# A decoder layer on one core: another order of set-up, padded step and second-bias matmuls, and the layer norms' scaling on GpSimd

### What is the reference?

```python
# state-space block: d_inner 256, d_state 16, d_conv 4, dt_rank 8
x_in, z = split(x @ W_in.T)
x_conv = silu(conv_b + sum_k xp[:, k:k + L] * conv_w[:, k])
dt_lo, Bm, Cm = split(x_conv @ W_xp.T, [8, 24])
dt = softplus(dt_lo @ W_dt.T + b_dt)
h = exp(dt * A) * h + dt * Bm * x_conv          # for each token and state n
y = (sum_n h * Cm + x_conv * D) * silu(z)
x = layernorm(x + y @ W_out.T)                  # (x - mean) / sqrt(var + eps)
x = layernorm(x + cross_attention(x, ctx))      # 16 heads of 8
x = layernorm(x + sum_e combine[:, e] * (gelu(x @ fc1[e].T + b1[e]) @ fc2[e].T + b2[e]))
```

### What does the change do?

In the set-up the memsets that TensorE needs come first, the tap diagonals are spread before the output bias is made, each half of the taps is awaited by itself, ScalarE's tables are loaded by activations of one column ahead of their first use, iteration 0 has its own order on ScalarE, and the split of the first expert weight moves from the first scan iteration to the end of the set-up. The step and second-bias matmuls take all 128 partitions, the added ones zeros in weights or data. The scale and shift of the three layer norms move from ScalarE to GpSimd. In the steady iteration several instructions on TensorE, ScalarE, VectorE, GpSimd and in the DMA queue change places; of that reordering only the beginning of TensorE's is shown.

```diff
@@ -134,7 +134,7 @@
         rl = probs_t[:, 0, :].rearrange("p (i t e) -> p i t e", i=4, t=NT)
         rm = probs_t[:, 1, 0:6 * NT].rearrange("p (i t) -> p i t", i=6)
         att_cols = att[:].rearrange("p t d -> p (t d)")
-        comb_t, low, c_part, dt_low = x1t[0:NEXP], att_cols[64:104], att_cols[80:96], att_cols[96:96 + DTR]
+        comb_t, low, c_part = x1t[0:NEXP], att_cols[64:104], att_cols[80:96]
         ones_row = x2t[0:1, 0:P]
 
         def pc(name, a=0, b=None, rows=P, row0=0):
@@ -142,6 +142,7 @@
             return par[row0:row0 + rows, lo + a:(hi if b is None else lo + b)]
 
         ident, neg_a = pc("ident"), pc("a_log")
+        b2_pad = pc("w_in", P, 2 * P)
         comb = pc("w_in", 0, 2 * NT * NEXP).rearrange("p (q t e) -> p q t e", q=2, t=NT)
 
 
@@ -232,6 +233,8 @@
         def a_bank(name):
             return a_ps[bank(name)]
 
+        spread_ps = [a_bank("x0"), a_ps[1 - bank("x0")]]
+
         def wait_bank_read(eng, it, name):
 
 
@@ -279,7 +282,7 @@
 
             return state[:, (S * NSTATE + n) % STATE_RING]
 
-        SETUP_DVE = 14
+        SETUP_DVE = 18
 
         block = ctx.enter_context(nc.Block())
...
@@ -323,6 +326,7 @@
 
             def store_out(O, p):
                 sp.wait_ge(ln_out[2], at(O, 4, 4))
+                sp.wait_ge(stored, at(O, 16, 0))
                 sp.dma_start(out[O], acc[:, p]).then_inc(stored, 16)
 
...
@@ -366,17 +369,15 @@
         @block.tensor
         def _(pe):
 
+            pe.wait_ge(diag_done, HALVES * NCONV)
+            pe.wait_ge(setup["dve"], 2)
+            for h in range(HALVES):
+                pe.matmul(spread_ps[h][:], ones[:].to_broadcast([P, P]), probs[:, 0, h * TOK:(h + 1) * TOK],
+                          start=True, stop=True).then_inc(spread_done, 1)
             pe.wait_ge(par_in, 16)
-            pe.wait_ge(setup["dve"], 2)
             pe.matmul(f_ps[:, 0:D], pc("bv").to_broadcast([P, P]), pc("wo"), start=True, stop=False)
             pe.matmul(f_ps[:, 0:D], ones_row, pc("bo_row", rows=1), start=False, stop=True)\
                 .then_inc(setup["pe"], 1)
-            pe.wait_ge(setup["dve"], 3)
-            pe.wait_ge(diag_done, HALVES * NCONV)
-            for h in range(HALVES):
-                pe.matmul(a_ps[h][:], ones[:].to_broadcast([P, P]), probs[:, 0, h * TOK:(h + 1) * TOK],
-                          start=True, stop=True).then_inc(spread_done, 1)
-            pe.wait_ge(setup["act"], 2)
 
             def hidden(it, c, u):
...
@@ -405,8 +406,8 @@
                 pe.wait_ge(combt_done, at(M, 1, 1))
                 pe.wait_ge(acc_done, acc_count(M, "b2"))
                 for t in range(NT):
-                    mm = pe.matmul(y_ps[:, t * P:(t + 1) * P], comb_t[:, t * P:(t + 1) * P],
-                                   pc("b2_rows", rows=NEXP), start=True, stop=True)
+                    mm = pe.matmul(y_ps[:, t * P:(t + 1) * P], x1t[:, t * P:(t + 1) * P],
+                                   b2_pad, start=True, stop=True)
                 mm.then_inc(y_filled, 1)
 
...
@@ -538,6 +539,8 @@
                 name = f"x{h}"
                 sh = NCONV - 1 - k
                 if sh == 0:
+                    if isinstance(it, int) and it == START["X"]:
+                        pe.wait_ge(taps_done, h + 1)
                     if h == 0:
                         pe.wait_ge(xt_in, at(X, 16, 16))
...
@@ -566,8 +569,8 @@
                 wait_bank_read(pe, it, f"dt{h}")
                 if h == 0:
                     pe.wait_ge(low_done, at(F, 1, 1))
-                pe.matmul(f_ps[:], pc("w_dt_rows", h * P, (h + 1) * P, DTR, 96),
-                          dt_low, start=True, stop=True).then_inc(f_filled, 1)
+                pe.matmul(f_ps[:], pc("w_dt_rows", h * P, (h + 1) * P),
+                          att_cols, start=True, stop=True).then_inc(f_filled, 1)
 
             def broadcast_b(S, q, n):
...
@@ -580,6 +583,9 @@
             def iteration(it, p):
                 c = chunks_of(it)
                 X, F, S, A, M, O = (c.get(x) for x in "XFSAMO")
+                if isinstance(it, int) and it == START["F"]:
+                    pe.wait_ge(setup["act"], 2)
+                    pe.wait_ge(setup["dve"], SETUP_DVE - 2)
                 if isinstance(it, int) and it == START["M"]:
                     pe.wait_ge(setup["dve"], SETUP_DVE)
...
@@ -602,20 +608,22 @@
                     v_proj(it, A, 0, 1)
                 if O is not None:
                     hidden(it, O, 28)
+                    project(O, 6, 0)
                     hidden(it, O, 29)
-                    project(O, 6, 0)
                 if M is not None:
                     router(it, M)
                 if O is not None:
                     hidden(it, O, 30)
-                    hidden(it, O, 31)
+                if A is not None:
+                    out_proj(it, A, p, 0)
+                if O is not None:
                     project(O, 6, 1)
                 if A is not None:
-                    out_proj(it, A, p, 0)
                     out_proj(it, A, p, 1)
                 if O is not None:
                     project(O, 6, 2)
                     project(O, 6, 3)
+                    hidden(it, O, 31)
                 if S is not None:
...
@@ -803,8 +809,6 @@
                     project(M, 5, 2)
                     project(M, 5, 3)
 
-            pe.wait_ge(setup["dve"], SETUP_DVE - 2)
-            pe.wait_ge(taps_done, HALVES)
             run(pe, iteration)
 
 
@@ -815,7 +819,8 @@
             act.activation(neg_a, pc("a_log"), ACT.Exp).then_inc(setup["act"], 1)
             act.wait_ge(setup["pe"], 1)
             act.activation(bo[:], f_ps[:, 0:D], ACT.Copy).then_inc(setup["act"], 1)
-            act.wait_ge(setup["dve"], SETUP_DVE - 2)
+            act.activation(warm[:], ones[:], ACT.Silu).then_inc(setup["act"], 1)
+            act.wait_ge(setup["dve"], SETUP_DVE - 5)
 
             def per_seq(ap):
                 return ap.rearrange("p (b t) -> p b t", b=NB)
@@ -838,12 +843,6 @@
                 act.activation(hid[:, u % HID_RING, :], h_ps[u % 2][:], ACT.Gelu_apprx_tanh,
                                bias=pc("b1", u, u + 1)).then_inc(gelu_done, 1)
 
-            def ln_scale(c, i, dst, t):
-                if t == 0:
-                    act.wait_ge(ln_const[i], at(c, 4, 4))
-                act.activation(dst[:, t, :], dst[:, t, :], ACT.Identity, scale=ln_rs[:, i, t:t + 1],
-                               bias=ln_shift[:, i, t:t + 1]).then_inc(ln_out[i], 1)
-
             def x2t_copy(M):
                 act.wait_ge(m_filled, m_count(M, "x2t"))
...
@@ -934,6 +933,10 @@
                 act.activation(ysum[:, p, h, :], xc[:, p, h, :], ACT.Copy, scale=pc("skip_d", h, h + 1))\
                     .then_inc(skip_done, 1)
 
+            def load_exp_table():
+                act.wait_ge(setup["act"], 3)
+                act.activation(warm[:], ones[:], ACT.Exp).then_inc(setup["act"], 1)
+
             def softplus_part(F, p, h, k):
 
...
@@ -956,236 +959,246 @@
                 X, F, S, A, M, O = (c.get(x) for x in "XFSAMO")
                 if isinstance(it, int) and it == START["M"]:
                     act.wait_ge(setup["dve"], SETUP_DVE)
-                if M is not None:
-                    ln_scale(M, 1, x2, 0)
-                    ln_scale(M, 1, x2, 1)
-                    ln_scale(M, 1, x2, 2)
-                    ln_scale(M, 1, x2, 3)
...
+                if isinstance(it, int) and it == 0:
+                    if F is not None:
+                        low_copy(F)
+                        load_exp_table()
+                        softplus_part(F, p, 0, 0)
+                        softplus_part(F, p, 0, 1)
+                        softplus_exp(F, p, 0)
+                        softplus_part(F, p, 1, 0)
+                        softplus_part(F, p, 1, 1)
+                        softplus_exp(F, p, 1)
+                        softplus_ln(F, p, 0)
+                        softplus_ln(F, p, 1)
+                        step_decay(F, p, 0, 0)
+                        step_decay(F, p, 0, 1)
+                        skip_term(F, A, p, 0)
+                    if X is not None:
+                        x_copy(X, 1 - p, 0)
+                    if F is not None:
+                        skip_term(F, A, p, 1)
+                        step_decay(F, p, 1, 0)
+                        step_decay(F, p, 1, 1)
+                        step_decay(F, p, 2, 0)
+                        step_decay(F, p, 2, 1)
+                    if X is not None:
+                        x_copy(X, 1 - p, 1)
+                        x_silu(X, 1 - p, 0)
+                        x_silu(X, 1 - p, 1)
+                else:
+                    if O is not None:
+                        gelu(O, 24)
+                        gelu(O, 25)
+                    if A is not None:
+                        k_part(A, 0)
+                    if M is not None:
...
@@ -1200,15 +1213,30 @@
```

(181 more changed lines are left out.)

343 lines of the change are left out of this document (205 added, 138 removed).

### What did one profiled run look like?

How to read it: one execution, slowest core, us unless ns; L and a number is a source line. 1 busy time by engine, 2 the same in 40 slices (tenths; PEclk the granted TensorE clock), 3 DMA queues, 4 the chain that set the end, 5 groups by cost and what they waited for, 6 DMA issues and landing times.

```text
span 1772.5 us, 32087 instructions
## 1 busy us (share of the span) xinstructions
PE 1613.0 (91%) x11432; PEld 1209.0 (68%) x11432; DVE 1497.4 (84%) x2280; ACT 1509.6 (85%) x2311; POOL 1345.9 (76%) x743
## 2 busy tenths in 40 slices
PE   6347689999999999999999999999999999999997
PEld 2114357777777777777777777777777777777876
DVE  3988999898989999898979999899989999994321
ACT  4555679999999999999989999999999998987652
POOL 0899979797978979796968979697878979793000
PEclk8566889999999999999999999999999999999999
DMA  4111112121211212121112112121112112110000
GB/s 166 46 56 60 54 49 61 43 61 49 63 35 61 61 49 66 44 61 50 61 37 62 60 48 68 37 66 36 58 55 61 60 44 60 49 55 1 7 1 13
DMA packets 47194, 91.88 MB, mean 52 GB/s; under 512 B 5424, under 2 KB 5424, under 8 KB 46768
## 3 DMA queue, kind: packets, MB, share of 16 engines
q1 hardware_dynamic: 47024, 89.66, 16.2%
HBM read 84.92 MB, written 4.72 MB: 51 GB/s over the span
## 4 chain that ended last, share of the span: by engine, by line
ACT 31%; PE 30%; DVE 16%; issue 14%; POOL 8%; ACTq 0%; DVEq 0%; POOLq 0%
PE y_ps L399 10%; ACT hid L838 5%; ACT decay L829 5%; DVE state L1312 5%; DVE in_ps L1305 4%; POOL state L1504 4%; ACT L838 4%; ACT L829 4%; PE a_ps L424 3%; POOL ysum L1513 3%; DVE du L1355 3%; PE h_ps L389 3%; PE a_ps L546 2%; PE h_ps L391 2%; ACT x L844 2%
## 5 line engine op out<-in xcount | busy, mean ns | idle before, releaser
L1504 POOL TENSOR_TENSOR state<-state,c_all 128x1024 f32<-128x1024 f32 x256 | 628.9, 2462 | 188.6 <-DVE state L1312 186.7
L1513 POOL TENSOR_TENSOR ysum<-ysum,state 128x1024 f32<-128x1024 f32 x256 | 615.7, 2405 | 21.7 <-POOL state L1504 0.9
L1312 DVE TENSOR_TENSOR_SCAN state<-decay,in_ps 128x1024 f32<-128x1024 f32 x256 | 584.1, 2282 | 30.6 <-ACT decay L829 10.4
L399 PEld LDWEIGHTS y_ps<-w2s,hid 128*128 128x128 f32 x4096 | 491.2, 192 | 59.6 <-issue 36.6
L399 PE MATMUL y_ps<-w2s,hid 128*128 128x128 f32 x4096 | 515.8, 277 | 8.9 <-DVE acc L1288 8.1
L829 ACT ACTIVATE decay<-dt,par 128x504 f32<-128x504 f32 x512 | 336.4, 705 | 26.4 <-DVE state L1312 25.1
L1305 DVE TENSOR_TENSOR in_ps<-b_ps,du 128x1024 f32<-128x1024 f32 x256 | 313.2, 1224 | 36.7 <-PE b_ps L577 33.7
L838 ACT ACTIVATE hid<-h_ps,par 128x512 f32<-128x512 f32 x256 | 176.9, 691 | 79.1 <-PE h_ps L391 77.6
L577 PE MATMUL b_ps<-bc,select_r 128*128 128x512 f32 x256 | 145.3, 568 | 67.1 <-DVE in_ps L1305 59.4
L838 ACT ACTIVATE hid<-f_ps,par 128x512 f32<-128x512 f32 x256 | 177.0, 691 | 7.0 <-PE f_ps L391 6.2
L1288 DVE SCALAR_TENSOR_TENSOR acc<-y_ps,par,acc 128x128 f32<-128x128 f32 x448 | 124.5, 340 | 63.3 <-PE y_ps L399 63.3
(11 more groups left out here) (130 smaller groups left out, 2644.0 us busy)
## 6 DMA issues: line engine op xcount, KB each, us to landing
c_all<-c_rows SPq DMA_DIRECT2D x256, 256.0 KB, 3.2
xt<-x_t SPq DMA_DIRECT2D x16, 256.0 KB, 3.5
ctxs<-ctx_t SPq DMA_DIRECT2D x16, 256.0 KB, 4.0
xtok<-x_tok SPq DMA_DIRECT2D x16, 256.0 KB, 4.2
out<-acc SPq DMA_DIRECT2D x16, 256.0 KB, 3.4
hid<-w SPq DMA_DIRECT2D x1, 2048.0 KB, 9.8
w2s<-w SPq DMA_DIRECT2D x1, 2048.0 KB, 14.2
par<-params SPq DMA_DIRECT2D x1, 1005.5 KB, 5.0
```

The lines of the kernel that those rows point to most:

```text
L399: mm = pe.matmul(y_ps[:, t * P:(t + 1) * P], hid[:, u % HID_RING, t * P:(t + 1) * P], w2s[:, u * D:(u + 1) * D], start=j == 0, stop=j == H ...
L1312: dve.tensor_tensor_scan(state_of(S, n).rearrange("p h t -> p (h t)"), decay[:, n % DECAY_RING].rearrange("p h t -> p (h t)"), in_ps[:].re ...
L1504: pool.tensor_tensor(h, h, c_all[:, n % C_RING, :].unsqueeze(1).to_broadcast([P, HALVES, TOK]), ALU.mult).then_inc(prod_done, 1)
L1513: pool.tensor_tensor(ysum[:, q], ysum[:, q], state_of(S, n), ALU.add).then_inc(add_done, 1)
```

### How long did it take before?

| | before |
|---|---|
| time, median of 3 runs (lowest to highest) | 1769.87 us (1767.46 to 1773.14) |
| profiled execution: its own time | 1774.29 us |
| profiled execution: span | 1772.5 us |
| TensorE busy | 1613.0 us (91%) |
| ScalarE busy | 1509.6 us (85%) |
| VectorE busy | 1497.4 us (84%) |
| GpSimd busy | 1345.9 us (76%) |
| mean granted TensorE clock | 0.957 of full speed |

### Did it help?

The kernel now needs 2.1% more time.

The changed kernel takes 1806.43 us, the median of 5 runs (1804.69 to 1810.15), against 1769.87 us before on the same chip (1766.43 to 1773.14, 5 runs): the ratio is 1.0211, with a 95% interval of 1.0191 to 1.0231. It is slower by 36.6 us, almost exactly as much as it was forecast to be faster. The profiled execution has a span of 1808.4 us, with a mean granted TensorE clock of 0.947 (before 0.957).

What follows compares the result with a forecast made beforehand. It saw little room on any engine, TensorE busiest (486.63 of 500 us), and a chain of waits with gelu and decay on ScalarE. 1769.9 - 12 (set-up) - 25 (ScalarE) gave about 1734 us, range 1702 to 1757.

Steps and rivals of the forecast that it cites:

- a shorter set-up: Before the first scan: earlier x taps, ScalarE tables loaded ahead and the moved weight split bring that scan about 12 us earlier.
- relief of ScalarE: Steady iterations: twelve layer-norm scales leave ScalarE, 5.3 us each iteration; gain put at 2 us per iteration, about 25 us.
- the new order of instructions: Steady iteration: the new interleaving of instructions was counted as neutral, with no time given to it.
- An iteration: Steady state before the change: about 103 us by the repeating chain of waits, with gelu and decay pieces on ScalarE.
- The cost of a scale: Layer-norm scales on GpSimd: estimated 0.46 us for 128x128, 5.5 us more per iteration against 16 us idle.
- the named danger: GpSimd's scales delay products and adds that return scan buffers: 2 us more per iteration, near 1790 us; slower overall 0.08.
- The wider matmuls: Step and second-bias matmuls on TensorE: same columns, so given no gain or cost.

### Why was the prediction wrong?

The prediction said 1734 us, from a shorter set-up (12 us) and from relief of ScalarE (25 us), and counted the new order of instructions as neutral. (Its terms add up to 1732.9 us, a slip without weight.) The kernel took 1806.4 us, against 1769.9 us before.

- **Counting the new order of instructions as neutral is the step that failed.** The change moved the second of two step sums on VectorE from in front of a scan to behind it, directly before the two step products, and the first one place later too. These operations read both inputs from SBUF, and each of them that follows another waits until GpSimd's running operation, 2.6 us long, is over: the first product went from 0.66 to 2.86 us. VectorE's stretch up to the last softmax normalisation grew by 2.4 us, TensorE waited 3.5 us for it instead of 0.7 us, and behind that wait its granted clock fell to the lower level for a while (0.83 in the 10 us from its end, 1.00 before). The iteration went from 100.1 to 103.4 us. With only the old order of these four operations put back, everything else of the change kept, the kernel took 1758.2 us, 48 us less: their new order is the main cause of the loss. The same exchange made alone in the kernel before cost 61 us, part of it a wait for a broadcast that the old order filled. With the products moved apart behind two scans the changed kernel took 1746.2 us. How much of the loss comes by TensorE's wait, by its clock and by VectorE's own later work, no run separates.
- **The signs were in the trace before.** Two equal products one behind the other took 0.66 and 2.85 us in each iteration, and the page of the profile gave the pair 3% of the chain of waits. The forecast asked which engine gets more work, and not what stands beside what.
- **The set-up was sized about right.** The first scan was to come 12 us earlier; it came at 38.84 instead of 48.78 us, 9.9 us earlier. At the first sum of the second bias 7 us of it were left (267.8 against 274.8 us). With only the old order of the step sums and products put back, all the rest of the change together was worth 13.6 us (1758.2 against 1771.8 us).
- **The relief of ScalarE was real, and by itself worth nothing: this term of 25 us failed too.** The scales were to save 2 us per iteration. Put alone onto GpSimd in the kernel before, they made it slower by 0.63% (0.41 to 0.86), 11 us; ScalarE only waited longer for TensorE (27.8 instead of 17.7 us in 500 us). Work on ScalarE, and scales that stand before transposes, were read as time that relief gives back; but in the kernel before TensorE was busy for 487 of 500 us, and it and its weight loads waited for scaled tiles for 0.8 us per iteration at most. An iteration was put at about 103 us; its mean was 100.1 us.
- **The cost of a scale was right, the named danger was not it.** An estimate of 0.46 us stood against a measured 0.45 us. The strongest way to the other side, scales in front of the products and adds on GpSimd, was given an increase of 2 us per iteration; by the run with the scales alone it is 0.2 us in full flow. The time did come out longer, but in a way that the prediction did not name.
- **The wider matmuls** were given nothing, and their groups show nothing: the step matmul was busy 39.9 us before and 38.7 us after, the second-bias matmul 18.5 and 18.4 us.

### What carries over to other kernels?

Where VectorE and GpSimd both work with little break, an exchange of VectorE instructions need not be neutral; here one cost 48 us. Try to place those that read two inputs from SBUF singly, behind a long operation that reads PSUM, and not one behind the other, and keep what another engine waits for out from behind them; here that took the changed kernel from 1806.4 to 1746.2 us. Before counting relief of one engine as a gain, check in the rows which engine's wait ends last; here ScalarE, with the scales alone moved away, had 5.3 us less to do per iteration and gave none of it back.

### What did the runs show of the hardware?

- A VectorE product of 128x512 with both inputs in SBUF took 0.66 us directly behind a scan (two took 1.29 us in the set-up, with GpSimd idle) and 2.86 us when it had to wait; two in a row waited for two operations of GpSimd, not for one. GpSimd started its next operation between them, and its own operations were longer there, 2.64 and 2.69 us instead of 2.36 and 2.38 us.
- TensorE's granted clock fell to the 1.2 GHz level around the end of waits of 3.3 to 3.6 us that came once in each iteration. In the 10 us from there it was 0.83 in the changed kernel and 0.71 to 0.83 in the kernel before with the new order; where that wait was 0.7 to 1.2 us (the kernel before, and the changed kernel with the old order put back) it was 1.00. Such a wait is not the only occasion: these last two kernels have single falls elsewhere (0.66 in 915 to 920 us of the kernel before, 0.66 in 1105 to 1110 us with the old order put back). So the late operation of VectorE cost TensorE time twice, in waiting (2.8 us more per iteration) and in clock (about 1.5 us, an estimate from the granted clock of one such stretch).
